# Clearing a finished stage's semaphores on GpSimd inside the next stage of a transformer kernel

**Trace summary.** One profiled execution on the slowest core, in us unless ns is written; L12 is line 12 of the kernel. 1 busy time (PEld: TensorE's weight loads), 2 busy tenths in 40 slices (PEclk: granted clock), 3 DMA queues, 4 the chain that ended last, 5 costly groups with the idle time before them and its releaser, 6 DMA issues. The chain is left out here.

```text
span 1540.2 us, 26065 instructions
## 1 busy us (share of the span) xinstructions
PE 1307.3 (85%) x8947; PEld 1068.2 (69%) x8947; DVE 1036.1 (67%) x2769; ACT 821.1 (53%) x1992; POOL 458.4 (30%) x568
## 2 busy tenths in 40 slices
PE   5899999999996039889999937799899899995886
PEld 4677777777776028789999925578678677763554
DVE  4687787787774314445555437877877877787776
ACT  4456666666662115556666524356456556655663
POOL 2633223223231430012222127423223222222352
PEclk9999999999996559999999969799999999998787
DMA  6440000000003134545566232000000000002000
GB/s 140 115 141 1 1 15 1 1 2 1 2 1 117 52 102 152 205 169 212 212 216 216 106 103 64 6 1 15 15 1 15 15 1 1 1 2 62 8 21 28
DMA packets 60666, 97.86 MB, mean 64 GB/s; under 512 B 27037, under 2 KB 50490, under 8 KB 54554
## 3 DMA queue, kind: packets, MB, share of 16 engines
q1 hardware_dynamic: 48634, 53.62, 11.3%
q0 software_dynamic: 8112, 41.91, 7.7%
q10 hardware_dynamic: 3792, 0.67, 0.3%
HBM read 83.86 MB, written 19.45 MB: 67 GB/s over the span
## 5 line engine op out<-in xcount | busy, mean ns | idle before, releaser
L670 POOL TENSOR_TENSOR att_probs<-att_probs,att_rsum 128x384 f32<-128x384 f32 x320 | 217.1, 700 | 584.7 <-DVE att_rsum L919 584.0
L769 ACT ACTIVATE att_probs<-att_s,att_negmax 128x256 f32<-128x256 f32 (+3 forms) x512 | 264.8, 527 | 183.4 <-DVE att_negmax L914 183.3
L1154 PE MATMUL att_ring<-ident,att_probs 128*128 128x128 f32 x1280 | 177.9, 281 | 26.4 <-DVE att_pT L938 10.0
L1594 PE MATMUL ex_y<-g_w,ex_a 128*128 128x256 f32 x736 | 190.6, 382 | 0.0
L1154 PEld LDWEIGHTS att_ring<-ident,att_probs 128*128 128x128 f32 x1280 | 137.8, 142 | 69.6 <-issue 40.3
L1496 ACT ACTIVATE ex_a<-ex_h,g_small 128x256 f32<-128x256 f32 x184 | 87.4, 475 | 179.7 <-PE ex_h L1581 177.8
L1532 DVE TENSOR_TENSOR ex_w_lo<-g_w,ex_w_hi 128x512 fp32r<-128x512 f32 x92 | 101.7, 1108 | 101.7 <-ACT ex_w_hi L1488 98.1
L1171 PE MATMUL att_ring<-att_pT,att_v 128*64 128x256 f32 (+1 forms) x1536 | 154.2, 350 | 0.0
L781 ACT ACTIVATE att_pT<-att_ring 128x512 f32<-128x512 f32 (+1 forms) x192 | 98.2, 555 | 87.5 <-PE att_ring L1154 87.5
L1581 PE MATMUL ex_h<-ex_t_hi,ex_w_hi 128*128 128x256 f32 x368 | 136.8, 372 | 2.3 <-DVE ex_t_lo L1526 2.3
L1594 PEld LDWEIGHTS ex_y<-g_w,ex_a 128*128 128x128 f32 x736 | 128.1, 192 | 10.3
(11 more groups left out here) (305 smaller groups left out, 3072.9 us busy)
## 6 DMA issues: line engine op xcount, KB each, us to landing
g_w<-in_L_ffn_fc_w SPq DMA_DIRECT2D x16, 1024.0 KB, 5.6
ex_rows<-sent_rows SPq DMA_DIRECT2D x23, 256.0 KB, 5.9
made_rows<-ex_y SPq DMA_DIRECT2D x23, 256.0 KB, 2.4
x_sb<-in_x SPq DMA_DIRECT2D x4, 512.0 KB, 6.0
out<-x_sb SPq DMA_DIRECT2D x4, 512.0 KB, 2.9
sent_rows<-in_x SPq DMA_DIRECT2D x1, 1792.0 KB, 24.5
c_rows<-in_ctx SPq DMA_DIRECT2D x3, 512.0 KB, 6.1
g_small<-small_rows SPq DMA_DIRECT2D x8, 134.0 KB, 5.8
```

Of the source, the lines that this page charges most:

```text
L670: pool.tensor_tensor(prob_tile(j, h), prob_tile(j, h), rsum[:, j, h:h + 1].to_broadcast([P, width[j]]), ALU.mult).then_inc(pool_norm_ready, 1)
L769: act.activation(prob_tile(j, h), s_ps[i % 2][:, h, 0:width[j]], ACT.Exp, bias=negmax[:, j, h:h + 1], accum_out=sums[:, j, h:h + 1], scale ...
L1154: last = pe.transpose(bank_of("T", n, q)[:, P * s:P * s + P], prob_tile(j, h)[:, P * t:P * t + P], m.ident[:, :])
L1594: last = pe.matmul(y_ps[j % 2][:, i, :], a_sb[:, n % RING, cols], raw2[:, j % 2, s, :], start=(s == 0 and i == 0), stop=(s == NF - 1), ski ...
```

**Starting point.**

- median of 3 runs: 1541.19 us (1540.64 to 1543.92)
- profiled execution, its own time: 1541.94 us
- profiled execution, span: 1540.2 us
- mean granted TensorE clock: 0.924 of full speed
- TensorE busy: 1307.3 us (85%)
- VectorE busy: 1036.1 us (67%)
- ScalarE busy: 821.1 us (53%)
- GpSimd busy: 458.4 us (30%)

**Task.**

```python
x = x + L0_xattn(layernorm(x), ctx)   # 16 heads of 64, causal
x = x + L0_ffn(layernorm(x))          # 8 experts, top 2 of 8 per token, gelu
x = x + L1_xattn(layernorm(x), ctx)   # 16 heads of 64, window |q - k| <= 128
x = x + L1_ffn(layernorm(x))          # base matmul + one adapter per batch, picked by reconstruction loss
```

**Patch.** The context no longer clears its semaphores when it closes; it adds them to a list, `m.past`. Each stage calls `clear_past` just ahead of its own Block, after its own semaphores are allocated, and that puts the clear of everything in the list on GpSimd's stream with no barrier behind it. The calls in `norm_inputs`, `attention`, `gates`, `experts` and `adapters` are alike. At the end of the program one clear and one barrier remain.

```diff
 @contextmanager
-def cleared_semaphores(nc):
+def stage_semaphores(nc, past):
     made = []
...
     yield make
-
-    nc.clear_and_free_semaphores(made)
-    nc.all_engine_barrier()
+    past.extend(made)
+
+
+def clear_past(nc, past):
+
+    if past:
+        nc.clear_and_free_semaphores(list(past))
+    past.clear()
...
 class Shared:
+        self.past = []
...
 def gates(nc, m, g):
...
-        make = ctx.enter_context(cleared_semaphores(nc))
+        make = ctx.enter_context(stage_semaphores(nc, m.past))
...
+        clear_past(nc, m.past)
         with nc.Block() as block:
...
 def program(nc, a, out):
...
             adapters(nc, m, uT32, *uT, w, out_dram)
+    clear_past(nc, m.past)
+    nc.all_engine_barrier()
```

More of the change, by code:

```diff
@@ L2039, in program @@
         m = Shared(sb)
-        tables_ready = ctx.enter_context(cleared_semaphores(nc))("tables_ready")
+        tables_ready = ctx.enter_context(stage_semaphores(nc, m.past))("tables_ready")
         def head_major(w):
@@ L2053, in program @@
             inner_sb = lambda n, shape, dtype: inner.enter_context(nc.sbuf_tensor(n, shape, dtype))
-            sem = inner.enter_context(cleared_semaphores(nc))
+            sem = inner.enter_context(stage_semaphores(nc, m.past))
             rows = Rows(sem, inner_sb, x_dram, ctx_dram, a["L0_xattn_b_O"].rearrange("(a n) -> a n", a=1))
@@ L2061, in program @@
             g = Experts(nc, inner_sb, lambda n, shape, dtype: inner.enter_context(nc.psum_tensor(n, shape, dtype)),
-                        inner.enter_context(cleared_semaphores(nc)), a)
+                        inner.enter_context(stage_semaphores(nc, m.past)), a)
             with ExitStack() as gating:
@@ L2073, in program @@
             uT = [inner_sb(n, [P, KD, TOK], F32R) for n in ("ad_uT_hi", "ad_uT_lo")]
-            w = Adapters(inner_sb, inner.enter_context(cleared_semaphores(nc)))
+            w = Adapters(inner_sb, inner.enter_context(stage_semaphores(nc, m.past)))
             norm_inputs(nc, m, "in2", lambda sp: w.load(sp, a), *uT, uT32=uT32)
             adapters(nc, m, uT32, *uT, w, out_dram)
+    clear_past(nc, m.past)
+    nc.all_engine_barrier()
 def kernel(**inputs):
```

**Outcome.** About level: a run takes 0.36% less time than it did.

The changed kernel takes 1536.98 us (median of 10 runs, 1533.96 to 1539.09) against 1541.14 us before (median of 10, 1540.11 to 1544.54). By the medians that is 4.2 us less. The ratio is 0.9964 with a 95% interval of 0.9954 to 0.9975, which is 5.5 us, between 3.9 and 7.1. The profiled execution took 1533.96 us, its span is 1532.2 us, TensorE's mean granted clock 0.922. Busy times are as before (TensorE 1307.5 us, VectorE 1036.2, ScalarE 820.4, GpSimd 456.8): no work was removed.

A forecast was written before the change was run, and what follows sets the result against it. The prediction held that no engine bounds the kernel where the change acts, since all stand still between stages. 4.5 us less 0.7 is about 3.8 us, so 1541.2 becomes 1537.4 us, range 1535.4 to 1540.2.

The forecast's parts named there:

- ten of them at 4.5 us: Between stages: SyncE waited 0.45 us in each of eleven barriers; removing ten saves 4.5 us, all on the path.
- the moved clear is hidden: In both norm stages and the adapters: GpSimd is not wanted at once, so the clear adds no time.
- the clear stays on the path where GpSimd leads: Gates, experts, attention 1: a drain and clear take 0.17 to about 0.45 us; three give back 0.5 to 1.0 us.
- 0.7 was allowed: Amount subtracted from the 4.5 us for clears staying on the path in gates, experts and attention 1.
- the 3.8 us: Whole kernel: predicted gain, 4.5 us for ten barriers less 0.7 us for clears still on the path.
- one strong way to a slower kernel: Experts' start: 60 more matmuls at the lower clock, 0.13 us each, add 7.8 us, ending at about 1545 us.

**Why the prediction was right, and where a step missed.**

The kernel became faster because all engines stand still at a barrier, and ten of eleven barriers went. Between the stages the engines that lead wait 4.3 us less in sum. The time fell by 4.2 us by the medians and by 5.5 us by the ratio (0.9964, interval 0.9954 to 0.9975); a second set of ten runs of the changed kernel gave 4.7 and 4.3 us. The forecast was 1537.4 us, and 1536.98 us came out.

The forecast priced a barrier, with the clear in front of it, at 0.45 us and ten of them at 4.5 us. That price was SyncE's wait alone. From one meeting of the engines to the next the eleven barriers and their clears took 5.8 us in the trace of the kernel before, 0.53 us each; what the forecast left out lies between SyncE's release and its next wait. Of the 5.8 us, 1.06 us stayed at the end of the program and 0.44 us went back to the path in gates and experts, which leaves the 4.3.

Putting the ten barriers back alone, with the clears still deferred, lengthened the waits between the stages by 3.0 us, 0.3 us a barrier; the clears that had run in front of them account for the remaining 1.3 us. By its time that kernel was as slow as the one before (1543.68 against 1542.49 us), and 70 more barriers cost 29.8 us, 0.43 us each. So the barriers are the main cause and the deferred clears the smaller part. Whether a barrier costs more than the 0.3 to 0.4 us by which it lengthens the gaps stays open: the times have it at 0.4 to 0.6 us, with an uncertainty that nearly covers the difference.

The forecast said that the moved clear is hidden in both norm stages and in the adapters. It is: VectorE starts 1.21, 0.77 and 0.48 us earlier there, which is all of what the barriers and clears had taken at these places.

The forecast said that the clear stays on the path where GpSimd leads, in gates, experts and attention 1, and gives back 0.5 to 1.0 us. By its own prices, 0.17 to 0.45 us for each of three, the upper end should have been 1.4. For gates and experts the step holds: leaving out those two clears shortened VectorE's wait for GpSimd's first tiles in gates from 1.10 to 0.87 us and the way to the first scatter of experts from 1.05 to 0.84 us, 0.44 us together. For attention 1 the step was wrong. GpSimd does begin with its gather, but TensorE's first matmul waits for a weight that SyncE loads and ScalarE and VectorE split, and that path gained 1.0 us (TensorE's wait fell from 16.95 to 15.84 us in one pair of traces and from 16.83 to 15.95 in the other).

A second step missed at the end of the program. Ten barriers at the same price counts two of the last three, 0.9 us; the end became only 0.34 us shorter. All that the last stage and the program had opened is cleared there at once, in four drains and clears in a row, and SyncE stands 1.0 us in the one barrier behind them. Over ten barriers the price was 0.8 us too low, the end was credited with about 0.55 us that stayed, and the clears gave back 0.44 us where 0.7 was allowed. These misses cancel in part, and that the 3.8 us came so near the measured gain is to that extent luck.

The forecast named one strong way to a slower kernel, that the shifted stages hold TensorE longer at its lower clock at the start of the experts. It did not come. The first matmul at 0.28 us follows the first transpose by 9.1 us in both traces of the kernel before and by 7.1 and 6.5 us in those of the changed one. It was 9.5 us with the ten barriers back and 8.4 us without the clears ahead of gates and experts; but with one barrier put back ahead of experts it was 6.5 us, and with 70 more barriers in the program 7.0, so the moment does not follow the barriers alone. What sets it stays open.

The first traces of the two kernels differ by 8.0 us, more than the gain. Read stage by stage they would show experts 2.1 us faster; the second trace of the kernel before has experts at 376.2 us, shorter than either trace of the changed one (376.3 and 376.4 us). TensorE's granted clock differs between traces: in one stretch of 3.3 us within experts it was 0.50 in the first trace of the kernel before and 1.00 in the second, where 23 matmul instructions ran instead of 13. What repeats within 0.12 us is the gaps, and only they are put down to the change. Even a gap can be lost again behind it: the end of norm 2 ran at a granted clock of 0.50 in the first trace of the changed kernel and at 0.99 before, and the stage with its gap took 13.99 instead of 14.04 us, though the gap had lost 0.77.

**What to carry to other kernels.**

Count the meetings of all engines per change of stage: here an empty one lengthened the gaps by 0.3 to 0.4 us, and work that one engine did in front of it made all the others wait for that too. Work such as the clearing of semaphores can be moved behind the meeting, onto an engine that the next stage does not begin with; where that engine leads, it stays on the path, as in gates and experts. At this size compare the same gap in several traces, since whole stages of one and the same kernel wander by 2 us: experts took 378.4 and 376.2 us in two traces of the kernel before.

**What the runs showed that was not expected.**

A barrier's own records are 7 to 51 ns long in the kernel before, yet with no clear in front one costs 0.33 us in a gap (VectorE's wait ahead of gates went from 2.23 to 2.56 us when one was put back there). The Trainium skill, page Perfetto Trace Analysis, section Sequencer-only Instruction (DRAIN, etc), says that for such instructions the profile holds only the execution, and leaves out the wait for the semaphore and the time in which its update spreads; the trace agrees: the price shows in the start of the next instruction and in no record.

The Block of gates ends later behind its work in the changed kernel. VectorE's last work there ends 0.42 us ahead of the Block's end in both traces of the kernel before, and 0.80 us in both of the changed one; VectorE's drain at that place is longer. Before and then changed (ns min/median/max, first and last start):

```profile
L1274 DVEq DRAIN  x1: 17/17/17, 515.8 to 515.8; - x1
```

```profile
L1283 DVEq DRAIN  x1: 103/103/103, 513.2 to 513.2; - x1
```

That takes back more than the 0.24 us by which the gap ahead of gates became shorter. It is not the deferral as such: with the ten barriers put back, or 70 added, the clears still deferred, it is 0.42 us again. What it is stays open.

GpSimd's last drain in experts takes 6.3 us, and the other engines, done by 881.6 us, wait for it. Changed kernel, instructions of the Block's end (ns min/median/max, first and last start):

```profile
L1431 SPq DRAIN  x1: 123/123/123, 881.4 to 881.4; - x1
...
L1431 POOLq DRAIN  x1: 6345/6345/6345, 883.3 to 883.3; - x1
L1431 SPq EVENT_SEMAPHORE  x1: 17/17/17, 889.8 to 889.8; - x1
```

It is 6.34 to 6.35 us in all eight traces of this case, and so it is longer than everything this change took away. What it waits for was not tried.
